# Four engines' work orders written out piece by piece, with two generators on VectorE

### What is the reference?

```
for layer in (0, 1):
    xn = layernorm(x)                       # over the 256 features
    s  = mixer(xn)                          # layer 0: wavelets + attention; layer 1: state space
    g  = silu(ffn(xn))                      # layer 0: four matmul layers;   layer 1: 8 experts
    x  = x + s * g
# layer 0 mixer: two levels of 4-tap depthwise filters (stride 2), linear attention over the
#   256 low positions (16 heads), two levels of synthesis filters, layernorm of xn + result
# layer 0 ffn:   h = silu(xn w1 s1) * (xn w2 s2); h = gelu(h h1); h = gelu(h h2); h w3  (hidden 1024)
# layer 1 mixer: xn = layernorm(x); delta = softplus(xn Wd + bd); B, C = xn Wbc + bbc
#   for n in range(16): h = exp(delta * A[n]) * h_before + delta * B[n] * xn; y += C[n] * h
#   o = x + y + D * xn;  mixer = o + gelu(layernorm(o) W1 + b1) W2 + b2
# layer 1 ffn:   rms norm, logits of 8 experts, top 2, softmax of the two;
#   p1 = x mlp1[e]; (min(p1[0::2], 7) * sigmoid(1.702 g) * (clip(p1[1::2]) + 1)) mlp2[e], weighted
```

### What does the change do?

The loops `opening`, `batch` and `closing` of POOL, ACT, PE and DVE become `opening`, `turn` and `closing`, written as plain lists of calls. The pieces are the same, and so are the buffers, the semaphores and the waits inside each piece (the wait on `cs_done` in the wavelets stays, with its condition written another way). Their order on each engine differs from before and no longer follows one pattern. On VectorE the wavelets (`wavelets_and_attention`) and the two gate routines (`expert_choice`, `expert_weights`) become generators that stop after each operation; `run(steps, count)` takes some operations of one, and other pieces stand between. The diff is cut to the core, with one part of the new lists for VectorE and PE; the lists of the other engines and the openings are of the same kind. The scan's C products that GpSimd makes stay on the same states.

```diff
-            def batch(b0, b1, last=False):
-                for c in range(NC):
-                    for n in range(NS):
-
-                        late = ended(n) if b0 is not None else []
-                        if b1 is not None:
-                            state_input(b1, c, n)
-
-                        for task in late[:1]:
-                            if task < KF and (c, n) != (0, 0):
-                                ffn_task(b0, c, task)
-                        if b1 is not None:
-                            state_scan(b1, c, n)
-                        for task in late[:1]:
-                            if task < KF and (c, n) == (0, 0):
-                                ffn_task(b0, c, task)
-                        for task in late[1:2]:
-                            if task < KF:
-                                ffn_task(b0, c, task)
-                        if b1 is not None:
-                            state_output(b1, c, n)
-
-                        if b1 is not None and c == 1:
-                            if n == 5:
...
-                if b0 is not None:
-                    wavelets_and_attention(b0, b1, wave)
...
-                    for r in range(Q + LAG):
-                        if r == NQ + LAG_DOWN:
-                            expert_sum(b1, 0)
-                        if r < Q:
-                            expert_clip(b1, r)
-                        if 1 <= r <= Q:
-                            expert_scale(b1, r - 1)
-                        if b0 is not None:
...
+            def run(steps, count=1):
+                for _ in range(count):
+                    next(steps)
+
+            def wavelets_and_attention(b, w):
                 n = 0
 
                 def step(ins):
                     nonlocal n
                     n += 1
                     ins.then_inc(conv.sem, 1)
-                    if beside is not None:
-
-                        beside(n)
+                    yield
 
...
-                    analysis(xn, L, lambda t: w.l1b[:, t, 1:half + 1], lambda t: w.h1b[:, t, 1:half + 1], [t])
-                if b1 is not None:
-                    lf_center(b1, 1)
+                    yield from analysis(xn, L, lambda t: w.l1b[:, t, 1:half + 1], lambda t: w.h1b[:, t, 1:half + 1], [t])
                 settle(0)
-                analysis(w.l1b, half, lambda t: w.l2[:, t, :], lambda t: w.h2b[:, t, 1:quarter + 1])
...
-                if b1 is not None:
-                    lf_scale(b1, 1)
-                    expert_norm(b1, 0)
+                yield
                 dve.wait_ge(q_exp.sem, q_exp.at(b, 1))
                 dve.scalar_tensor_tensor(w.q0[:], w.l2[:], 0.0, w.qe[:], ALU.max, ALU.add).then_inc(q_done.sem, 1)
-                if b1 is not None:
-                    expert_norm(b1, 1)
+                yield
                 dve.wait_ge(q_done.sem, q_done.at(b, 1))
...
-            def gate_steps(b, at, beside):
+            def gate_steps(b, at):
 
                 def step(ins):
                     nonlocal at
                     at += 1
                     ins.then_inc(gate_step.sem, 1)
-                    if beside is not None:
-                        beside(at % GATE_STEPS)
+                    yield
                     dve.wait_ge(gate_step.sem, gate_step.at(b, at))
                 return step
 
-            def expert_choice(b, part=0, beside=None):
-                step = gate_steps(b, part * GATE_STEPS, beside)
+            def expert_choice(b, part=0):
+                step = gate_steps(b, part * GATE_STEPS)
                 js = blocks(b, part)
...
+            def turn(row, last):
+
+                ffn_half(row, 0, 0, 0); ffn_half(row, 0, 0, 1); spread_b(row - 1, 0, 0); ffn_half(row, 0, 1, 0)
...
+                ffn_half(row, 0, 23, 1); spread_b(row - 1, 0, 15); spread_b(row - 1, 1, 0); project(row, 0, 6)
+                spread_c(row - 1, 0, 15); project(row, 0, 7); ffn_half(row, 1, 0, 0); spread_c(row - 1, 1, 0)
+                spread_b(row - 1, 1, 1); ffn_half(row, 1, 0, 1); ffn_half(row, 1, 1, 0); ffn_half(row, 1, 1, 1)
+                ffn_half(row, 1, 2, 0); ffn_half(row, 1, 2, 1); ffn_half(row, 1, 3, 0); ffn_half(row, 1, 3, 1)
+                ffn_half(row, 1, 4, 0); ffn_half(row, 1, 4, 1); ffn_half(row, 1, 5, 0); spread_c(row - 1, 1, 1)
+                ffn_half(row, 1, 5, 1); spread_b(row - 1, 1, 2); ffn_half(row, 1, 6, 0); ffn_half(row, 1, 6, 1)
+                ffn_half(row, 1, 7, 0); spread_c(row - 1, 1, 2); ffn_half(row, 1, 7, 1); ffn_half(row, 1, 8, 1)
...
+                project(row, 1, 6); project(row, 1, 7); lf_average(row - 1, 1, True); hidden1(row - 1, 0, 0, True)
+                hidden1(row - 1, 0, 1, True); hidden2(row - 1, 0, 0); hidden1(row - 1, 0, 2, True)
+                lf_variance(row - 1, 1); hidden2(row - 1, 0, 1); hidden1(row - 1, 0, 3, True); expert_mean(row - 1, 0)
+                hidden1(row - 1, 0, 4, True); hidden1(row - 1, 0, 5, True); hidden2(row - 1, 0, 2)
+                hidden2(row - 1, 0, 3); expert_mean(row - 1, 1); attention_turn(row, wave); hidden2(row - 1, 0, 4)
+                hidden2(row - 1, 0, 5); hidden1(row - 1, 0, 6, True); hidden1(row - 1, 0, 7, True)
...
+            def turn(row, last):
+
+                weights = expert_weights(row - 1); choice = expert_choice(row - 1)
+                conv_steps = wavelets_and_attention(row, wave); state_input(row - 1, 0, 0); state_scan(row - 1, 0, 0)
+                ffn_task(row, 0, 0); ffn_task(row, 0, 1); state_input(row - 1, 0, 1); state_output(row - 1, 0, 0)
+                ffn_task(row, 0, 2); state_scan(row - 1, 0, 1); ffn_task(row, 0, 3); ffn_task(row, 0, 4)
+                state_output(row - 1, 0, 1); ffn_task(row, 0, 5); state_input(row - 1, 0, 2)
+                state_scan(row - 1, 0, 2); ffn_task(row, 0, 6); ffn_task(row, 0, 7); state_output(row - 1, 0, 2)
+                state_input(row - 1, 0, 3); state_scan(row - 1, 0, 3); state_output(row - 1, 0, 3)
...
+                state_output(row - 1, 0, 14); state_input(row - 1, 0, 15); state_scan(row - 1, 0, 15)
+                state_output(row - 1, 0, 15); state_input(row - 1, 1, 0); state_scan(row - 1, 1, 0)
+                ffn_task(row, 1, 0); state_output(row - 1, 1, 0); ffn_task(row, 1, 1); state_input(row - 1, 1, 1)
+                ffn_task(row, 1, 2); ffn_task(row, 1, 3); state_scan(row - 1, 1, 1); ffn_task(row, 1, 4)
+                ffn_task(row, 1, 5); state_output(row - 1, 1, 1); state_input(row - 1, 1, 2)
...
+                run(conv_steps, 12); lf_center(row - 1, 1); run(conv_steps, 31); lf_scale(row - 1, 1)
+                run(conv_steps, 3); expert_norm(row - 1, 0); expert_norm(row - 1, 1); run(choice, 11); run(conv_steps)
+                run(choice, 3); run(weights, 5); run(conv_steps); run(weights, 4); block_out(row - 1, 0)
+                run(conv_steps, 4); run(weights); run(conv_steps); run(weights); run(conv_steps, 8); run(weights)
+                run(conv_steps, 10); expert_parts(row - 1, 0); expert_parts(row - 1, 1); run(conv_steps, 21)
+                expert_clip(row - 1, 0); expert_clip(row - 1, 1); expert_scale(row - 1, 0); expert_scale(row - 1, 1)
+                expert_clip(row - 1, 2); expert_clip(row - 1, 3); lb_center(row, 0, wave); expert_scale(row - 1, 2)
+                expert_clip(row - 1, 4); expert_scale(row - 1, 3); expert_clip(row - 1, 5); block_out(row - 1, 1)
+                expert_scale(row - 1, 4); lb_scale(row, 0, wave); expert_scale(row - 1, 5); expert_clip(row - 1, 6)
+                expert_clip(row - 1, 7); expert_scale(row - 1, 6); expert_scale(row - 1, 7); expert_clip(row - 1, 8)
...
+                expert_sum(row - 1, 0); expert_scale(row - 1, 20); expert_clip(row - 1, 21); expert_scale(row - 1, 21)
+                head_z0(row, 0); expert_clip(row - 1, 22); expert_scale(row - 1, 22); head_z1(row, 0)
...
+            def closing(b):
...
+                weights1 = expert_weights(b, 1); choice1 = expert_choice(b, 1); weights0 = expert_weights(b, 0)
+                choice0 = expert_choice(b, 0); state_input(b, 0, 0); state_scan(b, 0, 0); state_output(b, 0, 0)
+                state_input(b, 0, 1); state_scan(b, 0, 1); state_input(b, 0, 2); state_scan(b, 0, 2)
+                head_center(b, 1); expert_norm(b, 0); state_input(b, 0, 3); run(choice0); state_scan(b, 0, 3)
+                state_output(b, 0, 2); run(choice0, 12); state_input(b, 0, 4); run(choice0); state_scan(b, 0, 4)
+                state_output(b, 0, 4); run(weights0, 5); head_norm(b, 1); state_input(b, 0, 5); state_scan(b, 0, 5)
...
```

More of the change, by code:

```diff
@@ L863, in closing @@
-            def closing(b):
[L865 to L886, removed]
+                ffn_task(0, 0, 0); ffn_task(0, 0, 1); ffn_task(0, 0, 2); ffn_task(0, 0, 3); ffn_task(0, 0, 4)
@@ new lines, in opening @@
+                ffn_task(0, 1, 18); ffn_task(0, 1, 19); ffn_task(0, 1, 20); ffn_task(0, 1, 21); ffn_task(0, 1, 22)
+                ffn_task(0, 1, 23); l0_product(0, 1, wave0); l0_out(0, 1, wave0)
```

(69 more changed lines are left out.)

951 lines of the change are left out of this document (427 added, 524 removed).

### What does the profiler show before the change?

One profiled execution on the slowest core, in us unless ns is written; L12 is line 12 of the kernel. 1 busy time (PEld: TensorE's weight loads), 2 busy tenths in 40 slices (PEclk: granted clock), 3 DMA queues, 4 the chain that ended last, 5 costly groups with the idle time before them and its releaser, 6 DMA issues. The chain is left out here.

```text
span 1801.8 us, 16539 instructions
## 1 busy us (share of the span) xinstructions
PE 1456.6 (81%) x5296; PEld 628.9 (35%) x5296; DVE 1386.9 (77%) x1736; ACT 1142.9 (63%) x1575; POOL 973.2 (54%) x616
## 2 busy tenths in 40 slices
PE   4899889899888789899897779889897764654676
PEld 1354334344333234434343324434343221111232
DVE  2683268899688878889688878989678869989844
ACT  3536678777527668868527668878526754465565
POOL 2132164667009775757008875756107864784854
PEclk9999999999999889999999989999999885686989
DMA  8001000000201000000201000000100200000000
GB/s 197 1 10 50 1 12 1 24 1 1 82 0 36 24 24 1 24 1 0 82 0 36 24 24 1 19 6 1 70 12 15 114 24 0 1 1 0 0 12 12
DMA packets 12600, 42.43 MB, mean 24 GB/s; under 512 B 1866, under 2 KB 1890, under 8 KB 10466
## 3 DMA queue, kind: packets, MB, share of 16 engines
q1 hardware_dynamic: 11698, 35.08, 5.3%
q0 software_dynamic: 816, 6.30, 1.6%
HBM read 38.23 MB, written 4.19 MB: 24 GB/s over the span
## 5 line engine op out<-in xcount | busy, mean ns | idle before, releaser
L795 POOL TENSOR_TENSOR gate<-gate,lin 128x512 f32<-128x512 f32 x120 | 154.8, 1290 | 346.2 <-DVE lin L2407 341.2
L772 POOL TENSOR_TENSOR gx<-gx,sy 128x1024 f32<-128x1024 f32 x120 | 292.7, 2439 | 37.9 <-DVE sy L2288 33.0
L1171 ACT ACTIVATE gate<-gate 128x512 f32<-128x512 f32 x128 | 80.2, 627 | 163.2 <-DVE gate L2396 163.0
L1531 PE MATMUL psf<-g1p,h2w 128*128 128x512 f16 x768 | 182.2, 386 | 0.6 <-ACT tf L958 0.6
L750 POOL TENSOR_TENSOR g2p<-tf,g2p 128x512 fp32r<-128x512 f32 x64 | 86.1, 1351 | 163.7 <-ACT g2p L981 163.7
L2255 DVE TENSOR_TENSOR psu<-so,psu 128x1024 f32<-128x1024 f32 x128 | 156.5, 1223 | 17.8 <-PE psu L1655 17.0
L1078 ACT ACTIVATE da<-delta,aneg 128x512 f32<-128x512 f32 x256 | 163.5, 710 | 4.3 <-DVE st L2272 3.7
L2272 DVE TENSOR_TENSOR_SCAN st<-da,carry,psu 128x512 f32<-128x512 f32 x128 | 156.8, 1267 | 8.4 <-ACT carry L1093 6.6
L1817 PE MATMUL psu<-ap,mw 128*128 128x512 f16 x384 | 109.0, 413 | 54.3 <-POOL ap L800 54.2
L2272 DVE TENSOR_TENSOR_SCAN st<-da,psu 128x512 f32<-128x512 f32 x128 | 149.1, 1206 | 1.9 <-issue 0.3
L800 POOL TENSOR_TENSOR ap<-gate,ap 128x512 f16<-128x512 f32 x116 | 142.9, 1234 | 0.0
(11 more groups left out here) (395 smaller groups left out, 3359.3 us busy)
## 6 DMA issues: line engine op xcount, KB each, us to landing
mw<-in_mlp_w SPq DMA_DIRECT2D x3, 2048.0 KB, 8.0
xn<-in_x SPq DMA_DIRECT2D x8, 512.0 KB, 5.9
wf<-in_wf SPq DMA_DIRECT2D x4, 1024.0 KB, 4.8
xr<-in_x SPq DMA_DIRECT2D x8, 512.0 KB, 3.7
x<-gx SPq DMA_DIRECT2D x8, 512.0 KB, 3.8
out<-outc SPq DMA_DIRECT2D x8, 512.0 KB, 3.1
mw<-in_mlp_w SPq DMA_DIRECT2D x3, 1024.0 KB, 10.1
h1w<-in_h POOLq DMA_DIRECT2D x1, 2048.0 KB, 12.7
```

The lines of the kernel that those rows point to most:

```text
L772: pool.tensor_tensor(out, chunk(gx, c), sy[:, n % 2], ALU.add).then_inc(y_acc.sem, 1)
L795: pool.tensor_tensor(gate[:, r % NG], gate[:, r % NG], lin_at(b, r)[:], ALU.mult)\
L1531: last = pe.matmul(banks[m], w[:, t, cols], src[:, half, t], start=(t == 0 and half == 0), stop=(t == KF - 1 and half == 1))
```

### What were the times without the change?

| | value |
|---|---|
| median of 3 runs | 1805.95 us |
| the profiled execution | 1803.55 us, span 1801.8 us |
| PE matmul busy | 1456.6 us (81%), 5296 instructions |
| DVE busy | 1386.9 us (77%), 1736 |
| ACT (ScalarE) busy | 1142.9 us (63%), 1575 |
| POOL (GpSimd) busy | 973.2 us (54%), 616 |
| mean DMA rate | 24 GB/s |

### What did the forecast say?

PE and VectorE were taken to alternate as the limit, with at most about 55 us a turn to win. Gains of 54 (turns) + 12 (closing) + 2 (opening) = 68 us gave 1738 us, range 1665 to 1800 us.

### Faster or slower?

Change in run time: -4.1%.

The kernel after takes 1731.03 us (median of 4 runs, 1727.02 to 1735.73) against 1805.06 us (4 runs, 1804.12 to 1808.54) for the one before: a ratio of 0.9587, with a 95% interval from 0.956 to 0.9615. It is 74 us faster. The profiled execution took 1727.02 us, with a span of 1725.3.

The account below looks back on a forecast made before the run.

Parts of the forecast that it names:

- the closing: In the kernel's last 182 us: about 12 us to be won from 61 us of VectorE idling.
- no work goes away, so idle time is what can be won: Whole kernel: only order changes, so at most about 55 us a turn, 165 us in three turns, can be had.
- The third: In the three turns: a third of PE's idle time is won, 18 us a turn, 54 us in all.
- the second part of the turn: Wavelets and experts, up to the next row's first matmuls: the turns' gain was expected here.
- the mechanism: Wavelet stretch: norms, choice and wavelet operations alternating singly fill part of VectorE's holes, where it works 9.34 us in 25.
- the expert tiles come earlier: Expert tiles: they come earlier, where GpSimd waits 341.2 us over four rows, 85 a row; not itself a price.
- The opening: At the kernel's start: bound by PE, its order nearly kept, 2 us gained.
- The way to the other side: State scan: order fits other durations, VectorE loses 8 us in each of six chunks, 1854 us; chance of slower 0.13.

### Why the prediction came out right, and where its reasons failed

The prediction was 1738 us, with a range from 1665 to 1800; the kernel takes 1731.03 us, 74 us less than before.

**The main cause.** The largest piece of the gain, 28.3 of the 76.5 us between the two profiled executions, is the stretch in which VectorE does the wavelets and PE the experts' two hidden layers (85.7 to 76.3 us a turn). Its cause is PE's new order of the hidden layers together with the order of ScalarE that goes with it. With PE's old order of this stretch alone put back into the kernel after, the time went from 1731.03 to 1761.91 us, and the stretch back to 85.4 to 86.2 us, though ScalarE and VectorE kept their new orders. With VectorE's old coarse order put back instead it was only 1734.58 us, and 78.5 us for the stretch. PE's new order alone, put into the kernel before, made that slower by 36.6 us (99.6 us for the stretch): ScalarE, in its old order, stood 6.2 us for PE ahead of the exponential of q, and VectorE waited 12.9 us for that where it had been 7.1. Beside ScalarE's new order the same PE order, with VectorE's old one, takes 78.5 us. So of the 9.4 us a turn 7.2 come with the pair of PE and ScalarE, and 2.2 with VectorE's order.

Of the rest, 6 to 7.5 us are shown to come from one piece moved in the expert tiles, as told below. For the other 19 to 21 us there, and for the 16.4 us of the closing, the traces show where they were won, and no run shows by which order.

**Right in the main: no work goes away, so idle time is what can be won.** The prediction counted 55 us of PE idle in a turn of 410 and took a third of it, 18 us a turn, 54 in all. The three turns gave 0.9 + 28.3 + 26.8 = 56 us. In the second turn PE's waits for other engines in the hidden layers fell from 7.3 to 1.7 us, and the chain there from 79.2 to 70.2 us. The third was a guess; that it came so near is luck as to its size. Not all of the gain was idle time: PE's busy time over the kernel fell from 1456.6 to 1420.9 us. The trace after has 5229 of its 5296 matmuls; at their mean of 0.27 us the missing 67 are 18 us, an estimate, so that some 18 us are left by which the same matmuls took less time. PE's mean granted clock was 0.938 instead of 0.920.

**Right: the gain lies in the second part of the turn.** The part with the state scan took 207.2 us instead of 206.4 in the second turn, the wavelets and experts 185.0 instead of 203.3.

**Wrong: the mechanism.** The step that failed is that letting norms, expert choice and wavelet operations alternate singly on VectorE would fill its holes. That alternation taken back alone gave 1733.41 us, 2.4 more with ranges that overlap, and 1 us a turn in the stretch. VectorE's holes in this stretch were waits for the engines ahead of it: in the trace before, 7.1 us for ScalarE's exponential, 6.4 us for PE's hidden layer, 6.3 us for ScalarE's operation ahead of a norm. VectorE's own order decides what it does meanwhile; when the awaited value comes is decided by the order of the engine that makes it. The prediction read VectorE's low busy share (9.34 us in 25) and did not ask which wait ended last.

**Half right: the expert tiles come earlier.** GpSimd's wait for scaled tiles fell from 341.2 to 246.7 us. Most of that wait is no price, as the prediction said: once a turn GpSimd has next to nothing to do through the wavelet stretch. That wait fell from 86.6 to 77.2 us, by the 9.4 us that the stretch lost, 28 of the 94.5 us in three turns. The short waits between tiles fell by 40 us in the three turns and by 26 in the closing; which order did that no run shows. The tiles' own stretch gave 26.8 us more. Of that, three operations on VectorE for the next row (head_late), moved behind the last tile, where VectorE waits in any case, are a part: put back, they cost 7.5 us; moved alone in the kernel before, they gave 6.0 us in this stretch and 10.9 in all. Down matmuls evenly two tiles later are not the rest: in the kernel before with head_late already moved, that took about 24 us more (1819.93 against 1796.33). The other 19 to 21 us stay open. PE's old order of the experts beside the new ones of the other engines took 1833.9 us, 103 more than the kernel after, which shows that the orders depend on each other and gives no piece a price. PE's new order of the experts can't stand alone in the kernel before, since PE would spread expert 7 ahead of the up matmul of tile 14 while VectorE's old order scales tile 13 only behind the clip of tile 14, so each would wait for the other; this is read from the code, and no run has it.

**Undersized: the closing.** It was given 12 us and gave 16.4. In the trace 14.2 of them lie behind the first clip of its second chunk (97.2 to 83.0 us), and VectorE's waits for PE's up matmuls in the clips there fell from 36.1 to 25.9 us. No run took the closing's order alone. The opening got 2 us; the two traces differ by 4.2, but kernels with one and the same opening differed by up to 5.1, so nothing is shown there.

**The way to the other side did not come.** The fear was ten feed-forward halves, 16 us of PE, between two spreads of C in the state scan, at 8 us lost in each of six chunks, 48 us. The new list has such a run of ten only in the second chunk, so three times in the kernel, which by the same reckoning is 24 us and 1830 us. The state part kept its length (206.4 and 207.2 us in the second turn). It did not gain either: VectorE's idle time in it fell from 19.1 to 13.8 us, but its busy time rose from 187.25 to 193.37 us for the same 172 operations, as told below.

The Trainium skill, page "Perfetto Trace Analysis", section "Optimization Strategy", says to find the gaps on the engine that limits and which semaphore ends them, and to make those dependencies start sooner or complete faster. The trace agrees as far as it goes: VectorE's 7.1 us gap ended with ScalarE, and it left with ScalarE's order. What the runs here add is that a new order on one of these engines alone, PE, lost 36.6 us.

### What carries over to other kernels?

When engines run in-order lists, ask of each hole which engine's list makes the awaited value, and move that one; rearranging the list of the engine that waits gave 2.2 of 9.4 us a turn here. Move the orders of producer and consumer together: one new order among old ones cost 36.6 us and one old among new ones 103 us, so a piece tried alone and found slower is no verdict on it. Work that is not urgent goes into the hole that is there in any case: three operations moved behind the last tile gave 10.9 us in the kernel before, and moved back in the kernel after they cost 7.5.

### What did the runs show of the hardware?

**A VectorE operation of one shape lasted 0.67 or up to 2.85 us, depending on whether a GpSimd operation had begun before it.** The low part of a feed-forward piece (line, engine, operation; busy time and mean ns of one; idle time before it), in the state part of the second turn before:

```profile
L2049 DVE SCALAR_TENSOR_TENSOR g1p<-tf,g1p 128x512 f16<-128x512 f32 x16 | 12.9, 826 | 3.2 <-ACT g1p L976 3.2
```

The same operation after:

```profile
L1989 DVE SCALAR_TENSOR_TENSOR g1p<-tf,g1p 128x512 f16<-128x512 f32 x16 | 19.4, 1235 | 1.0 <-ACT g1p L983 1.0
```

Sixteen of them cost 6.5 us more; VectorE's busy time in that part rose by 6.1 us in all. The records after show when (start, duration, operation):

```profile
676.85 3.34 POOL L772 TENSOR_TENSOR gx<-gx,sy 128x1024 f32<-128x1024 f32 x1 [0.16 <-DVE sy L2217]
...
679.24 1.49 DVE L1989 SCALAR_TENSOR_TENSOR g1p<-tf,g1p 128x512 f16<-128x512 f32 x1
...
685.95 0.69 DVE L1989 SCALAR_TENSOR_TENSOR g1p<-tf,g1p 128x512 f16<-128x512 f32 x1
686.11 2.74 POOL L759 TENSOR_TENSOR sy<-st,c_row 128x1024 f32<-128x1024 f32 x1 [5.92 <-issue]
```

The first began while a GpSimd operation ran, and ended just behind it (680.73 against 680.19 us); the second began just ahead of one and was not lengthened. So it is in all 64 records of either kernel. In the kernel after, the 39 that no GpSimd operation overlaps took 0.67 to 0.69 us, and so did the 3 that had begun first; the 22 that began while one ran took 1.92 us in the mean, from 0.68 to 2.85, and each ended 0.55 to 0.64 us behind it. In the kernel before only 16 began so, with 1.16 us in the mean, and each ended 0.55 to 0.60 us behind it. So an order that starts more such operations while GpSimd works lengthens them. The Trainium skill, page "SBUF — State Buffer", section "Who interferes with whom", states that a VectorE instruction with two inputs in SBUF contends with a GpSimd instruction that reads SBUF, and that the order of issue decides which of the two is held up. The trace agrees: both inputs of this operation lie in SBUF, and its length went by which of the two had begun first.

**Behind a wait of 4.43 us PE ran at the lower of its two clock levels.** In the kernel before with PE's new hidden order, four matmuls ahead of the wait and four behind it:

```profile
892.05 1.88 PE L1701 MATMUL psy<-nrm,wf 128*128 128x512 f32 x4
...
898.37 3.78 PE L1701 MATMUL psy<-nrm,wf 128*128 128x512 f32 x4 [4.43 <-ACT hff L1140]
```

Four matmuls of the same shape took 3.78 instead of 1.88 us, at the lower of the two levels (1.2 and 2.4 GHz) instead of the higher. Over the stretch the granted clock was 0.90, and PE's busy time 79.56 us for 212 matmuls, against 74.61 us for 212 at 0.98 in the kernel before. So by PE's own time 5.0 of the 13.9 us that this stretch lost are longer matmuls, and 9.0 are waits. The Trainium skill, page "TensorE: Matmul & The Clock Gate", section "What's actually happening", names these two levels, the lower after idling; the trace agrees.
